# Cross-attention and quantised feed-forward: a first tile with half its scores made early, weight maxima later, x normalised on GpSimd

**Trace summary.** How to read it: one execution, slowest core, us unless ns; L and a number is a source line. 1 busy time by engine, 2 the same in 40 slices (tenths; PEclk the granted TensorE clock), 3 DMA queues, 4 the chain that set the end, 5 groups by cost and what they waited for, 6 DMA issues and landing times.

```text
span 690.9 us, 11109 instructions
## 1 busy us (share of the span) xinstructions
PE 616.2 (89%) x3644; PEld 389.7 (56%) x3668; DVE 545.6 (79%) x1058; ACT 412.2 (60%) x1097; POOL 174.0 (25%) x137
## 2 busy tenths in 40 slices
PE   2797999989999999998993895999999999699996
PEld 2656777667676776776762763444444444244442
DVE  3838689879899798897862687688888987876996
ACT  2537477676686775965762754464554664399700
POOL 3524624343461543524512600000000000001000
PEclk9887999999999999999998599799999999989999
DMA  8701213403632335105128031211111013349767
GB/s 298 262 0 62 76 63 123 137 17 122 154 122 66 88 121 152 53 10 173 62 101 208 1 103 61 77 61 62 62 61 61 0 62 138 137 168 296 133 111 175
DMA packets 34465, 73.23 MB, mean 106 GB/s; under 512 B 19563, under 2 KB 20075, under 8 KB 29048
## 3 DMA queue, kind: packets, MB, share of 16 engines
q1 hardware_dynamic: 33240, 65.10, 28.3%
q0 software_dynamic: 1184, 7.61, 5.9%
HBM read 45.83 MB, written 22.55 MB: 99 GB/s over the span
## 4 chain that ended last, share of the span: by engine, by line
PE 53%; DVE 14%; DMA 12%; ACT 9%; issue 6%; POOL 3%; SPq 2%; DVEq 0%; ACTq 0%; POOLq 0%
PE ps L1396 16%; PE ps L1166 10%; PE ps L1433 7%; PE ps L1235 6%; PE ps L1258 5%; ACT pr L546 5%; DMA wguT<-stage 3%; PE ps L1249 3%; DMA stage<-w_gu 2%; PE ps L1217 2%; DMA out<-x1in 2%; DMA wdT<-stage 2%; DVE nmx L813 2%; DVE hst L1067 2%; POOL pr L453 1%
## 5 line engine op out<-in xcount | busy, mean ns | idle before, releaser
L546 ACT ACTIVATE pr<-ps,nmx 128x77 f32<-128x77 f32 x512 | 134.0, 365 | 42.9 <-DVE nmx L813 42.2
L1396 PE MATMUL ps<-xqT,wguT 128*128 128x512 bf16 x687 | 156.0, 383 | 2.4 <-DVE xqT L1041 1.0
L1396 PEld LDWEIGHTS ps<-xqT,wguT 128*128 128x128 bf16 x704 | 68.0, 99 | 87.0 <-issue 4.1
L1258 PE MATMUL ps<-wo,oT 128*128 128x512 f32 x384 | 102.4, 414 | 7.5 <-DVE oT L841 6.7
L678 ACT ACTIVATE sg<-ps,sgu_x 128x512 f32<-128x512 f32 x88 | 60.5, 687 | 78.3 <-PE ps L1396 73.4
L453 POOL TENSOR_TENSOR pr<-pr,inv 128x616 f32<-128x616 f32 x64 | 77.9, 1217 | 107.5 <-DVE inv L828 107.5
L1166 PE MATMUL ps<-xT,wq 128*128 128x512 f32 x384 | 100.7, 414 | 2.7 <-POOL wq L439 2.2
L1258 PEld LDWEIGHTS ps<-wo,oT 128*128 128x128 f32 x384 | 71.8, 195 | 25.5 <-DVE oT L841 8.9
L1166 PEld LDWEIGHTS ps<-xT,wq 128*128 128x128 f32 x384 | 73.5, 198 | 19.0 <-POOL wq L439 2.4
L1217 PE MATMUL ps<-kbd,qT 64*128 64x154 f32 x768 | 56.5, 293 | 19.3 <-ACT pr L546 16.2
L1433 PE MATMUL ps<-wdT,wguT 128*128 128x512 bf16 x302 | 68.8, 388 | 3.8 <-DVE wguT L1106 3.5
(11 more groups left out here) (121 smaller groups left out, 824.8 us busy)
## 6 DMA issues: line engine op xcount, KB each, us to landing
xin<-x SPq DMA_DIRECT2D x8, 1024.0 KB, 6.5
res<-x SPq DMA_DIRECT2D x8, 1024.0 KB, 5.4
out<-res SPq DMA_DIRECT2D x8, 1024.0 KB, 4.5
x1in<-out SPq DMA_DIRECT2D x8, 1024.0 KB, 4.8
out<-x1in POOLq DMA_DIRECT2D x7, 1024.0 KB, 8.4
stage<-w_gu SPq DMA_DIRECT2D x11, 512.0 KB, 4.1
h_dram<-hst SPq DMA_DIRECT2D x22, 256.0 KB, 2.0
hs<-h_dram SPq DMA_DIRECT2D x2, 2816.0 KB, 11.1
```

The lines of the kernel that those rows point to most:

```text
L546: m = act.activation(pr[:, k, h * KEYS:(h + 1) * KEYS], src, ACT.Exp, bias=nmx[:, k, at:at + 1], scale=-1.0, **sums)
L1258: m = pe.matmul(o_bank(t, k), oT[:, a, g, k * P:(k + 1) * P], wo[:, b, g, :], start=(g == 0 and s == 0), stop=(g == KT - 1 and s == 2))
L1396: m = pe.matmul(ps[:, 2 * GU_BANK[n] + part, :], wguT[:, k, part * I + it * P:part * I + (it + 1) * P], xqT[:, par, k, :], start=(k == 0), ...
```

**Old kernel.**

| | before |
|---|---|
| time, median of 3 runs | 689.34 us (688.26 to 690.3) |
| profiled execution, its own time | 692.61 us |
| its span | 690.9 us |
| TensorE busy (PE) | 616.2 us, 89% |
| VectorE busy (DVE) | 545.6 us, 79% |
| ScalarE busy (ACT) | 412.2 us, 60% |
| GpSimd busy (POOL) | 174.0 us, 25% |

**Computes.**

```python
# 1: cross-attention, 16 heads of 32, 77 keys
xn = layernorm(x)
q, k, v = xn @ Wq.T + bq, ctx @ Wk.T + bk, ctx @ Wv.T + bv
x = x + (softmax(q k^T / sqrt(32)) v) @ Wo.T + bo
# 2: feed-forward with fake quantisation, inner size 1408
xq = act_fake_quant(layernorm(x), clip_x)      # one scale from the maximum over the whole tensor
wX = weight_fake_quant(w)                      # one scale per row: max(abs(row)) / 127
h  = act_fake_quant(silu(xq @ wG.T) * (xq @ wU.T), clip_down)
x  = x + h @ wD.T
```

**Change tried.** Five parts, in one diff:

- The maxima of the first weight block of a tile are taken in subtiles 2 and 3 (were 0 and 1) and its reciprocals at the end of the first half; SyncE reloads each staging buffer as soon as its own transposes have landed, before it turns the other; GpSimd rounds both blocks at the end.
- Layer norm 1 is applied (`ln1_out`) by GpSimd instead of VectorE, for all tiles but the first.
- The low part of Wq is made half by GpSimd and half by VectorE, and ScalarE copies Wq before it copies x. The first x is loaded in two halves, its mean comes before the scaling of the context, and a small exponential is run early on ScalarE.
- The first two k projections stand ahead of the transposes of the first x, which use four banks.
- In the first tile the scores of the first eight heads of all four subtiles are made between the projections of q; the tile itself makes those of the other eight heads, with the two v projections and the transposes of the next x. `nth_half` numbers the halves in the new order.

The diff:

```diff
@@ -242,16 +242,30 @@
             return t if isinstance(t, int) else eng.snap(t)
+        def begins(t):
+            return isinstance(t, int) and t == 0
+        def nth_half(t, k, hf):
+            return SUBS * hf + k if begins(t) else 2 * k + hf
+        def halves(t):
+            return [(k, hf) for hf in range(2) for k in range(SUBS)] if begins(t) else \
+                [(k, hf) for k in range(SUBS) for hf in range(2)]
         def x_bank(t, k):
             if isinstance(t, int) and t == 0:
-                return ps[:, k % 2, :]
+                return ps[:, k, :]
             return ps[:, 2 if k == KT - 1 else 0, :]
-        def s_bank(k, hf):
+        def s_bank(t, k, hf):
+            if begins(t) and hf:
+                return 4 + 2 * (k % 2)
             return 4 if hf else 2 + 4 * (k % 2)
         def o_bank(t, k):
@@ -269,7 +283,9 @@
         def _(sp):
-            sp.dma_start(xin[:, 0, :, :], x_v[0, 0]).then_inc(sem("ld_x0"), 16)
+            for h in range(2):
+                sp.dma_start(xin[:, 0, 2 * h:2 * h + 2, :], x_v[0, 0, :, 2 * h:2 * h + 2, :])\
+                  .then_inc(sem("ld_x0" if h else "ld_x0_half"), 16)
             sp.dma_start(bqk[:, 1, :], bk).then_inc(sem("ld_bk"), 16)
             sp.dma_start(ctx_sb, ctxT.rearrange("(k p) n -> p k n", p=P)).then_inc(sem("ld_ctx"), 16)
@@ -326,7 +342,8 @@
                     after(sp, "abs_dev", t - 2)
                     if first:
-                        sp.wait_ge(sem("w_split"), par + 1)
+                        sp.wait_ge(sem("w_split"), 2 * par + 1)
+                        sp.wait_ge(sem("w_split_q"), 1)
                     if not first:
                         sp.sem_inc(sem("sp_carry"), 1)
@@ -341,8 +358,6 @@
                             if not (first and u == 0):
                                 turn_w(t - 1, u)
-                        for u in range(2):
-                            if not (first and u == 0):
                                 pairs_turned(t - 1, u)
                             load_w(t, u)
@@ -432,40 +447,49 @@
                 done(pool.tensor_tensor(rs2[:, :], var2[:, :], half[:, :], ALU.pow), "ln2_rstd")
-            def w_trail(m):
+            def w_trail(m, groups):
                 raw, w = ((wq_raw, wq), (wo_raw, wo))[m]
                 pool.wait_ge(sem("w_lead"), m + 1)
-                pool.tensor_tensor(w[:, 1, :, :], raw, w[:, 0, :, :].bitcast(F32), ALU.subtract)\
-                    .then_inc(sem("w_split"), 1)
+                for h in groups:
+                    two = slice(2 * h, 2 * h + 2)
+                    pool.tensor_tensor(w[:, 1, two, :], raw[:, two, :], w[:, 0, two, :].bitcast(F32), ALU.subtract)\
+                        .then_inc(sem("w_split"), 1)
+            def ln1_out(t, par):
+                after(pool, "ln1_rstd", t)
+                for k in range(SUBS):
+                    row = xin[:, par, k, :]
+                    done(pool.tensor_scalar(row, row, mv1[:, k, 0:1], rstd1[:, k:k + 1], ALU.subtract, ALU.mult),
+                         "ln1_out")
             def tile(t, par, nth, first, last):
                 done(pool.tensor_tensor(res[:, par, :, :], res[:, par, :, :],
                                         bo_b[:, :].unsqueeze(1).to_broadcast([P, SUBS, C]), ALU.add), "res_bias")
-                for k in range(SUBS):
-                    for hf in range(2):
-                        after(pool, "inv_sum", t, 2 * k + hf)
-                        heads = slice(2 * GH * hf, 2 * GH * (hf + 1))
-                        rows = pr[:, k, :].rearrange("p (h n) -> p h n", n=KEYS)[:, heads]
-                        done(pool.tensor_tensor(rows, rows,
-                                                inv[:, k, heads].unsqueeze(2).to_broadcast([P, 2 * GH, KEYS]),
-                                                ALU.mult), "probs")
-                    if k == 2 and not (first and par == 0):
-                        w_round(t, 0)
-                if first and par == 0:
-                    w_trail(1)
+                for k, hf in halves(t):
+                    after(pool, "inv_sum", t, nth_half(t, k, hf))
+                    heads = slice(2 * GH * hf, 2 * GH * (hf + 1))
+                    rows = pr[:, k, :].rearrange("p (h n) -> p h n", n=KEYS)[:, heads]
+                    done(pool.tensor_tensor(rows, rows,
+                                            inv[:, k, heads].unsqueeze(2).to_broadcast([P, 2 * GH, KEYS]),
+                                            ALU.mult), "probs")
+                if begins(t):
+                    w_trail(1, range(2))
+                else:
+                    w_round(t, 0)
                 w_round(t, 1)
                 if not (first and par == 0):
                 if not last:
                     ln1(t + 2)
+                    ln1_out(t + 2, par)
             ln1(0)
-            w_trail(0)
+            w_trail(0, range(1))
             ln1(1)
+            ln1_out(1, 1)
             pool.wait_ge(sem("ld_bo"), 16)
             def body(i, first, last):
@@ -509,6 +533,8 @@
+            act.wait_ge(sem("magic"), 2)
+            act.activation(col(SPARE_ACT), col(NMAGIC), ACT.Exp)
             act.wait_ge(sem("kbd0"), 1)
             act.wait_ge(sem("k_scaled"), 2)
@@ -536,13 +562,12 @@
                 if k == 0 and hf == 0:
                     after(act, "inv_sum", t - 1)
-                after(act, "neg_max", t, 2 * k + hf)
+                after(act, "neg_max", t, nth_half(t, k, hf))
                 for h in range(2 * GH * hf, 2 * GH * (hf + 1)):
                     r, n = h % GH // 2, h // GH % 2 * 2 + h % 2
-                    src = ps[:, s_bank(k, hf) + r, n * KEYS:(n + 1) * KEYS]
+                    src = ps[:, s_bank(t, k, hf) + r, n * KEYS:(n + 1) * KEYS]
                     at = 2 * GH * hf + GH * r + n
-                    begin = isinstance(t, int) and t == 0
-                    sums = dict(accum_out=sm[:, k, h:h + 1]) if hf == 0 and not begin else {}
+                    sums = dict(accum_out=sm[:, k, h:h + 1]) if hf == 0 and not begins(t) else {}
                     m = act.activation(pr[:, k, h * KEYS:(h + 1) * KEYS], src, ACT.Exp, bias=nmx[:, k, at:at + 1],
                                        scale=-1.0, **sums)
@@ -574,13 +599,15 @@
             def tile(t, par, first, last):
                 for k in range(SUBS):
-                    if not last and k == SUBS - 1:
+                    if not last and k == SUBS - 1 and not first:
                         x_lead(t + 1, k)
-                    if not (first and k == 0):
+                    if not first:
                         exps(t, k, 0)
-                    if not last and k < SUBS - 1:
+                    if not last and k < SUBS - 1 and not first:
                         x_lead(t + 1, k)
                     exps(t, k, 1)
+                    if first:
+                        x_lead(t + 1, k)
                 if first:
                     w_lead(1)
@@ -599,19 +626,21 @@
                             abs_dev(t - 1, 1 - par, k)
-            x_lead(0, 0)
-            x_lead(0, 1)
             w_lead(0)
-            x_lead(0, 2)
-            x_lead(0, 3)
-            for g in range(KT):
-                k_lead(g)
-            act.wait_ge(sem("magic"), 2)
+            for k in range(KT):
+                x_lead(0, k)
+            k_lead(0)
+            k_lead(1)
+            k_lead(2)
             q_lead(0, 0)
+            k_lead(3)
             q_lead(0, 1)
             exps(0, 0, 0)
+            exps(0, 1, 0)
             q_lead(0, 2)
+            exps(0, 2, 0)
             q_lead(0, 3)
+            exps(0, 3, 0)
             act.wait_ge(sem("ld_cx"), 16)
@@ -805,24 +834,25 @@
             def neg_max(t, k, hf):
-                after(dve, "scores", t, 2 * k + hf)
+                after(dve, "scores", t, nth_half(t, k, hf))
                 heads = slice(2 * GH * hf, 2 * GH * (hf + 1))
-                src = ps[:, s_bank(k, hf):s_bank(k, hf) + 2, 0:GK].rearrange("p g (h n) -> p g h n", n=KEYS)
+                src = ps[:, s_bank(t, k, hf):s_bank(t, k, hf) + 2, 0:GK].rearrange("p g (h n) -> p g h n", n=KEYS)
                 if k == 0 and hf == 0:
                     after(dve, "exps", t - 1)
             def inv_sum(t, k, hf):
-                after(dve, "exps", t, 2 * k + hf)
+                after(dve, "exps", t, nth_half(t, k, hf))
                 heads = slice(2 * GH * hf, 2 * GH * (hf + 1))
-                if hf:
-                    done(dve.tensor_reduce(sm[:, k, heads], pr[:, k, :].rearrange("p (h n) -> p h n", n=KEYS)[:, heads],
-                                           AX.X, ALU.add), "row_sum")
-                    after(dve, "row_sum", t, k)
-                elif isinstance(t, int) and t == 0:
-                    dve.tensor_reduce(sm[:, k, heads], pr[:, k, :].rearrange("p (h n) -> p h n", n=KEYS)[:, heads],
-                                      AX.X, ALU.add).then_inc(sem("first_sum"), 1)
```

(130 more changed lines are left out.)

**Forecast.** TensorE was taken to set the pace, 93 to 96% busy in the attention tiles. From 689.3 us, 2 us for opening and first tile and 3 us for steady tiles gave 684.3; predicted 684.5 us, range 679.5 to 688.5.

**Effect.** The edit saved 0.56% of the run time.

The changed kernel takes 685.71 us (median of 13 runs, 683.56 to 689.22) where the kernel before, timed in the same runs, takes 689.71 us: a ratio of 0.9944, 95% interval 0.9922 to 0.9966, 4.0 us less. The profiled execution is the slowest of the 13 (689.22 us, a span of 687.5 us).

What follows compares the result with a forecast made beforehand.

Steps and rivals of the forecast that it cites:

- what reached TensorE is small: Steady tiles: VectorE waited 7.4 us in four places for reloaded weight buffers; only 5.7 us over 260 us reached TensorE.
- The opening and the first tile: Up to the q projection for the second tile: starts at about 61 us where it was 63.23, 2 us gained.
- The first q projection: Opening: halving the low part of Wq, with Wq copied before x, releases it about 3.5 us earlier than 22.63 us.
- The first scores: Opening: only 2.5 us earlier, since VectorE first does layer norm 1, three k parts and a q part.
- some 2 us: First tile: new idle time because x_T waits for a v_bias that VectorE does only after a maximum and a sum.
- Normalisation on GpSimd: Steady tiles: the 1.9 us leaving VectorE stood in a gap before ScalarE's last copy and give nothing.
- The middle tiles: Steady tiles: half of the 5.7 us of waits that reached TensorE comes back, 3 us over seven tiles.
- just inside the next q projection: Steady tiles: later reciprocals of the weight scales cost VectorE about 0.5 us per tile, fitting within that projection.
- The rival forecast: First tile leaves TensorE idle at lower clock, or reciprocals delay pT's first copy 0.6 us times seven: 691 us; slower by over 0.3%: 0.07.

**Why the prediction was right on the time and wrong in its steps.**

The prediction was 684.5 us (679.5 to 688.5), 4.8 us less than the 689.34 us known then; measured were 685.71 us, 4.0 us less than 689.71. The sign and the size came out by luck: a large gain that was not foreseen met two costs, one forecast as a gain and one as nothing.

- **The main cause, missed.** The kernel got faster because of its last attention tile. Before, the maximum of the first weight block stood at the start of the tile in VectorE's order, and its load came late: two 1 MB loads of x for the feed-forward part were issued ahead of the DMA transposes that had to free the buffer. VectorE stood 10.23 us, TensorE 10.76 us. With the maximum two subtiles later the stretch around the last tile takes 87.69 us in place of 97.28. Moving the maxima alone gave 676.42 us against 688.91; moving them in the last tile alone gave 680.64; leaving them and issuing those loads later gave 682.87. The failed step is the reading that of VectorE's waits for weight buffers "what reached TensorE is small", 5.7 us over 260 us: the waits had been read up to 320 us only, and the last tile, whose DMA traffic is unlike the others', was left out.
- **The opening and the first tile, forecast as 2 us gained: they cost.** Put in alone they took 694.46 us against 688.91, 5.5 us lost. The first q projection was to be 3.5 us earlier, by halving the low part of Wq between GpSimd and VectorE, and was 1.6 us earlier, at 21.04 us. GpSimd's half took 3.40 us and not half of 4.52, but it ended at 20.72 us; TensorE's own k projections ended at 20.49 us and VectorE's low part of x, now behind VectorE's half of Wq, at 20.90 us. So a faster half on GpSimd alone would have released hardly anything. The first scores were to be 2.5 us earlier and were 0.4 us later: the forecast counted three parts of k and one of q ahead of them on VectorE, behind the next tile's layer norm, and they wait for all four parts of k and two of q. TensorE stood 5.20 us there where it had stood 1.56, and behind that the granted clock was 0.50, at which a q projection took 5.40 us. With the statistics and the copies of x in another order the changed kernel took 676.29 us, and that projection 3.02 us. The idle time ahead of the transposes of x, which wait for the bias of v, was forecast as "some 2 us" and was 2.45 us. That the low clock came from the idle time is argued from their order, and was not tested by itself.
- **Normalisation on GpSimd, said to give nothing: it costs.** The kernel with later maxima took 676.42 us without it and, in another job, 684.18 us with it. GpSimd takes 2.07 us for what VectorE did in 0.54 us (128 x 512), and two small VectorE operations under it take 0.54 and 0.61 us in place of 0.15; behind them TensorE waits some 0.4 us longer for the last attention product of a tile. A middle tile at full clock took about 0.6 us more (45.16 to 45.41 us in place of 44.41 to 44.93), some 3.5 us over the six tiles that GpSimd normalises. Two middle tiles of that profile also ran at a granted clock of 0.96 and took 1.3 us more each. From the third tile to the eighth, 5 of 15 tiles ran at 0.96 in the three profiles with this normalisation, and 1 of 25 in the five without it. That points to the change, but there is one profile of each kernel, so the rest of the 7.8 us stays open (5.6 us, if the ratios to the kernel before are compared and not the medians).
- **The middle tiles, forecast to give back half of 5.7 us, 3 us in all: about right with the later maxima alone, and lost in the sum.** With the later maxima alone these tiles took 268.59 us, where the kernel before took 274.23 and three other kernels with the same middle tiles 271.79 to 273.56. All of VectorE's waits for weight buffers were gone there, and TensorE's waits fell from 12.9 to 10.2 us. This was net of a cost that the prediction had put aside: the later reciprocals, "just inside the next q projection", were not covered, and TensorE waited 0.68 to 0.79 us for the first attention product of each tile, where it had not waited. In the changed kernel the cost of the normalisation, and two tiles at a granted clock of 0.96 (46.68 and 46.97 us), took that back: 274.59 us.
- **The rival forecast** (691 us) named both dangers: an idle TensorE at a low granted clock in the first tile, and the later reciprocals holding up the first copy of pT by 0.6 us in each tile. Both came; the gain of the last tile outweighed them.

The parts do not add up exactly: by the medians 12.5 us gained, 5.5 lost and 7.8 lost make 0.8 lost, and 4.0 us gained were measured. The opening costs 5.5 us on the kernel before and only 1.5 us on top of the other two parts (685.7 against 684.2, in two jobs); by the ratios that is 4.3 to 8.3 us against an estimate of 1 us, give or take 2. The opening of one and the same program reached its end between 59.98 and 64.86 us in five profiles, with granted clocks of 0.66 to 1.00 from 30 to 40 us. How much of the difference is that was not settled. Nor were the single edits of the opening (the halved low part of Wq, the order of the k projections, the early scores) run apart.

**What to carry to other kernels.**

Read the waits of the first and the last round of a loop by themselves: VectorE's longest wait for a weight buffer was 3.3 us in the rounds that were read and 10.2 us in the last one, where other loads stood ahead of the one waited for. An operation on data of a late load should stand in its engine's order where the load has surely landed, since everything behind it on an in-order engine waits with it. Before a step is halved, look at what else ends beside it: the next one may start hardly earlier. Work moved to an idle engine is not free if it is four times slower there and lengthens the neighbour's small operations just ahead of a critical copy.

**What the runs showed of the hardware.**

- GpSimd's subtract and multiply by two per-row scalars, 128 x 512 in float32, took 2.07 us; its rounding of the same shape (scale by a per-row scalar, add a constant) 0.70 us; VectorE's normalisation 0.54 us.
- GpSimd's subtraction of two tiles took 4.52 us for 128 x 2048 on Wq, and 3.40 us for 128 x 1024 while VectorE subtracted the other half in 1.23 us. The same operation on Wo, in two halves of 128 x 1024 with no such operation on VectorE beside it, took 4.68 us for both, 2.34 us each. So the halving itself costs little, and the 1.1 us more fell where both engines subtracted at once.
- Ahead of the first scores, TensorE stood for 1.56 us in three profiles, and the granted clock from 30 to 40 us was 0.83, 0.83 and 1.00; for 2.71 us in one, and it was 1.00; for 3.4 us in two, and it was 0.66; for 5.10 us, 0.66; for 5.20 us, 0.50. The longer wait goes with the lower clock, but not strictly.
- Two DMA transposes of weights landed 10.6 us after their issue (median) behind 2 MB of loads, and 7.1 us after it without them; SyncE's rows for the issue of the two cover 11.58 and 5.91 us.
